# Cosine and sine in PSUM, another bank plan and another order of a pair of heads in a selective-scan layer between two mixture layers

### What is the reference?

```python
# for each head (64 heads, state 128, head dim 8), with x normalised
Bm = rmsnorm(x @ WB.T, Bn_w) + B_bias          # 128 rows per head
Cm = rmsnorm(x @ WC.T, Cn_w) + C_bias
theta_cumsum = jnp.cumsum((x @ Wth.T) * dt[..., None], axis=1)
Bm, Cm = rope(Bm, theta_cumsum), rope(Cm, theta_cumsum)   # cos and sin, 64 angles per head
# over the tokens t
h = alpha[t] * h + beta[t] * outer(B[t-1], x[t-1]) + gamma[t] * outer(B[t], x[t])
y[t] = C[t] @ h
out = (y * silu(x @ Wz.T)) @ Wout.T
```

### What does the change do?

- `cs_sn` (cosine and sine of a pair) was two buffers in SBUF and is one that spans two PSUM banks; the two banks come from those that the transposes and one half of the chunk products (`G`) used. So the sines of a pair are written only after the rotary products of the pair before.
- The transposes and projection 2 take bank 0, projections 0, 1 and 3 all take bank 1. `G` lies in halves of two other banks, and the outputs of two pairs, where four were gathered before, in half a bank (`Y_of`); they are added up every second pair.
- `Y1` and `Y2` become one step that issues their products by turns.
- The norm rows of B and C are placed side by side in 8 rows (28 to 35), and one transfer moves them where two did.
- The order within a turn changes on TensorE, ScalarE, VectorE and SyncE. Theta of pair n+2 is projected in the turn of n. VectorE applies the norms late in the turn, just ahead of the rotary products, and the reciprocal stands behind that. ScalarE makes the sines first, takes the square root early and then touches the sine once, on one element a row.

```diff
-        bank = [ctx.enter_context(nc.psum_tensor(f"bank{i}", [P, SEQ], F32)) for i in range(8)]
+        psum = lambda name, shape: ctx.enter_context(nc.psum_tensor(name, shape, F32))
+        bank = [psum(f"bank{i}", [P, SEQ])[:, :] for i in range(4)]
+        cs_sn = psum("cs_sn", [P, 2, SEQ])
+        bank += [cs_sn[:, i, :] for i in range(2)] + [psum(f"bank{i}", [P, SEQ])[:, :] for i in (6, 7)]
...
-            e.wait_ge(e_bt.sem, e_bt.at(2 * (m - 2)))
...
         def T_act3(e, m, j):
             e.wait_ge(e_nfr.sem, e_nfr.at(m + 1))
-            e.wait_ge(e_t.sem, e_t.at(2 * (m - 1)))
             e.activation(afr[:, :], nfr[:, :], ACT.Abs).then_inc(e_afr.sem, 1)
-            e.activation(cs_sn[j % 2][:, 1, :], nfr[:, :], ACT.Sin, scale=-TWO_PI)
+            e.wait_ge(e_t.sem, e_t.at(2 * m))
+            e.activation(cs_sn[:, 1, :], nfr[:, :], ACT.Sin, scale=-TWO_PI)
             e.wait_ge(e_afr.sem, e_afr.at(m + 1))
-            e.activation(cs_sn[j % 2][:, 0, :], afr[:, :], ACT.Sin, scale=-TWO_PI, bias=half_pi[:, 0:1]).then_inc(e_cs.sem, 1)
-
...
+        by_turns = lambda i: XBANK[i % 2]
+        beside_transposes = lambda i: XBANK[0 if i == 2 else 1]
+
+        def A_pe(e, m, j, cnt, parts=range(4), of=by_turns):
...
-                e.wait_ge(e_X.sem, e_X.at(4 * m + i - 1))
-                split_matmul(e, XBANK[i % 2][:, :], [(pair_w(wb[j % 2], i, k), xpair[k]) for k in range(KD)],
+                if of is by_turns:
+                    e.wait_ge(e_X.sem, e_X.at(4 * m + i - 1))
+                elif i == 2:
+                    e.wait_ge(e_bt.sem, e_bt.at(2 * (m - 3)))
+                else:
+                    e.wait_ge(e_X.sem, e_X.at(4 * m + (0, 1, 0, 2)[i]))
+                split_matmul(e, of(i)[:, :], [(pair_w(wb[j % 2], i, k), xpair[k]) for k in range(KD)],
                              True, True).then_inc(e_pj.sem, 1)
...
-            first = 6 - 2 * (j % 2)
             for eo in range(2):
                 for ty in range(2):
+                    first = 30 - 28 * (1 - ty) - 2 * (j % 2)
...
-            for ty in range(2):
-                rows = stdr[32 * ty:32 * ty + 4, :].rearrange("r (c w) -> r c w", w=32)
-                e.dma_start(rc_in[CL * ty:CL * ty + CL, :], rows).then_inc(a_r1.sem, 16)
+            e.dma_start(rc_in[:, :], stdr[NORM_ROWS, :].rearrange("r (c w) -> r c w", w=32)).then_inc(a_r1.sem, 16)
...
-        def K1_pe(e, p, j, with_F, with_T):
+        G_of = [W[3][:, 0:SEQ // 2], YB[:, SEQ // 2:]]
+
+        def G_pe(e, p, j):
             R = rot[j % 2]
             e.wait_ge(e_R.sem, e_R.at(p + 1))
             e.wait_ge(e_H.sem, e_H.at(p))
+            e.wait_ge(e_M.sem, e_M.at(p))
...
-                            o = dst[CL * (k % 2):CL * (k % 2) + CL, CL * t:CL * t + CL]
+                            o = G_of[a][CL * (k % 2):CL * (k % 2) + CL, CL * t:CL * t + CL]
...
+        def tr_pe(e, p, j, eo):
+            if eo == 0:
+                e.wait_ge(e_R.sem, e_R.at(p + 1))
+            e.wait_ge(e_bt.sem, e_bt.at(2 * p + eo))
+            for t in range(TT):
+                ins = e.transpose(XBANK[0][:, t * P:(t + 1) * P], rot[j % 2][:, eo, t * P:(t + 1) * P], ident[:, :])
+            ins.then_inc(e_bte.sem, 1)
+
...
-        def Y1_pe(e, p, j, yev):
-            if j == 0:
+        def Y_pe(e, p, j, yev):
+            R, y, hist = rot[j % 2], Y_of.rearrange("p (k w) -> p k w", k=NC), st[:, :].rearrange("p (a o d k) -> p o a d k", a=2, o=2, k=NC)
+            c4 = lambda a: a.rearrange("p (c k d) -> p c k d", k=2, d=HP)
+            w = PW * (j % 2)
+            if j % 2 == 0:
                 e.wait_ge(e_yev.sem, e_yev.at(yev))
-            y = YB[:, :].rearrange("p (k w) -> p k w", k=NC)
-            c4 = lambda a: a.rearrange("p (c k d) -> p c k d", k=2, d=HP)
-            for a in range(2):
-                for t in range(TT):
-                    o = y[0:CL, 2 * t:2 * t + 2, PW * j + HP * a:PW * j + HP * a + HP]
+            e.wait_ge(e_H.sem, e_H.at(p + 1))
+            for i in range(2 * (NC - 1)):
+                k, eo = 1 + i // 2, i % 2
+                if i < 2 * TT:
+                    a, t = i // TT, i % TT
+                    o = y[0:CL, 2 * t:2 * t + 2, w + HP * a:w + HP * a + HP]
                     e.matmul(o, m1[:, (a * TT + t) * CL:(a * TT + t + 1) * CL], c4(x1p[j][:, :])[:, a * TT + t],
                              start=True, stop=True)
-
-        def Y2_pe(e, p, j):
-            R, y, hist = rot[j % 2], YB[:, :].rearrange("p (k w) -> p k w", k=NC), st[:, :].rearrange("p (a o d k) -> p o a d k", a=2, o=2, k=NC)
-            c16 = slice(PW * j, PW * j + PW)
-            e.wait_ge(e_H.sem, e_H.at(p + 1))
-            for k in range(1, NC):
-                for eo in range(2):
-                    ins = e.matmul(y[CL:P, k, c16].rearrange("p (a d) -> p a d", a=2), R[:, 2 + eo, CL * k:CL * k + CL], hist[:, eo, :, :, k], start=eo == 0, stop=eo == 1)
+                ins = e.matmul(y[CL:P, k, w:w + PW].rearrange("p (a d) -> p a d", a=2), R[:, 2 + eo, CL * k:CL * k + CL], hist[:, eo, :, :, k], start=eo == 0, stop=eo == 1)
             ins.then_inc(e_Y.sem, 1)
...
-                if T:
-                    T_pe(e, n + 1, j + 1, tc)
-                if Y:
-                    Y1_pe(e, n - 2, (j - 2) % UN, b * NB + it)
-                if A:
-                    A_pe(e, n + 3, j + 3, ac, [0])
                 if SS:
                     ss_pe(e, n + 2, j)
                 if Y:
-                    Y2_pe(e, n - 2, (j - 2) % UN)
+                    Y_pe(e, n - 2, (j - 2) % UN, b * (NP // 2) + it * 2 + (j - 2) // 2)
+                if K:
+                    G_pe(e, p, jp)
+                    tr_pe(e, p, jp, 0)
                 if A:
-                    A_pe(e, n + 3, j + 3, ac, [1])
+                    A_pe(e, n + 3, j + 3, ac, [0], beside_transposes)
                 if last and j == 2:
                     unread(e, SSB[:, :], 8)
                 if last and j >= 2:
                     z_pe(e, b, j - 2)
                 if K:
-                    K1_pe(e, p, jp, True, T)
-                if A:
-                    A_pe(e, n + 3, j + 3, ac, [2])
+                    tr_pe(e, p, jp, 1)
+                if not (last and j >= 2):
+                    T_pe(e, n + 2, j + 2, tc)
...
                 if K:
                     K2_pe(e, p, jp)
                 if A:
-                    A_pe(e, n + 3, j + 3, ac, [3])
+                    A_pe(e, n + 3, j + 3, ac, [1, 2, 3], beside_transposes)
...
+                if not (first and j == 0):
+                    T_act3(e, n, j)
+                if T:
+                    T_act2(e, n + 1, j + 1)
+                if RG:
+                    R_act(e, gm + 1)
+                if K:
+                    K_act(e, p, jp, 0)
                 if A:
-                    e.wait_ge(e_t.sem, e_t.at(2 * n))
-                    A_copy_act(e, n + 3, j + 3, 0)
+                    A_act(e, n + 3, j + 3, [0], beside_transposes)
+                if last and j >= 2:
+                    z_act(e, b, j - 2)
...
+                if K:
+                    K_act(e, p, jp, 1)
                 if T:
                     XP_act(e, n + 1, j + 1, q + 1)
...
-                if RG:
-                    R_act(e, gm + 1)
                 if A:
-                    A_act(e, n + 3, j + 3, [1])
-                if K:
-                    K_act(e, p, jp)
-                if T:
-                    T_act3(e, n + 1, j + 1)
-                if last and j >= 2:
-                    z_act(e, b, j - 2)
-                if A:
-                    A_act(e, n + 3, j + 3, [2, 3])
+                    A_act(e, n + 3, j + 3, [1, 2, 3], beside_transposes)
...
+                    e.wait_ge(e_xcc.sem, e_xcc.at(n + 1))
+                    e.nop(nofuse=True)
                     own_pool(e, n + 1, q + 1)
...
                 if T:
                     T_dve1(e, n + 1, j + 1, b * (NP // 2) + it * 2 + (j + 1) // 2 + 1)
-                F_dve1(e, n, j, b * NB + it + 1)
                 F_dve2(e, n, j, b * (NP // 2) + it * 2 + j // 2 + 1)
                 if T:
                     T_dve2(e, n + 1, j + 1)
-                if j == 1 and not first:
-                    Y_dve(e, n - 2, q - 1 - UN, b * NB + it - 1, n + 1 + T)
+                if gathers(b):
+                    gather_turn_dve(e, b, n, q, it, j)
                 if is_first(b) and not last:
                     wb_low_dve(e, q + 4, j)
                 if is_first(b) and not (last and j >= 1):
                     th_low_dve(e, q + 3, j + 1)
-                early = last and j >= 1
-                if early:
-                    F_dve3(e, n, j, q, [0])
                 if K:
                     K_dve1(e, p, jp)
+                if j % 2 == 1 and not (first and j == 1):
+                    Y_dve(e, n - 2, q - 3, b * (NP // 2) + it * 2 + (j - 3) // 2, n + 1 + T)
+                F_dve1(e, n, j, b * NB + it + 1)
                 if RG:
                     R_dve(e, gm + 1)
-                if gathers(b):
```

(113 more changed lines are left out.)

9 lines of the change are left out of this document (3 added, 6 removed).

### What did one profiled run look like?

How to read it: one execution, slowest core, us unless ns; L and a number is a source line. 1 busy time by engine, 2 the same in 40 slices (tenths; PEclk the granted TensorE clock), 3 DMA queues, 4 the chain that set the end, 5 groups by cost and what they waited for, 6 DMA issues and landing times.

```text
span 3781.9 us, 83686 instructions
## 1 busy us (share of the span) xinstructions
PE 3034.6 (80%) x28752; PEld 2273.3 (60%) x28752; DVE 2574.2 (68%) x3830; ACT 1822.4 (48%) x3680; POOL 1763.3 (47%) x1420
## 2 busy tenths in 40 slices
PE   4239858788888989999868999989899998459583
PEld 3139746566666656666645666666576666349462
DVE  4223224799999579999965899885789998333135
ACT  1016534556665265656416666653666563136341
POOL 3540240455656236666512666662566665330435
PEclk7569978899999999999979999999999999779786
DMA  9537754565555255554405455541554552557564
GB/s 388 173 131 260 233 179 136 168 193 156 187 172 151 63 151 156 153 144 147 108 2 149 149 161 154 156 117 67 169 146 148 160 154 66 201 168 257 176 214 143
DMA packets 311256, 605.56 MB, mean 160 GB/s; under 512 B 59136, under 2 KB 159616, under 8 KB 310016
## 3 DMA queue, kind: packets, MB, share of 16 engines
q1 hardware_dynamic: 286464, 535.67, 45.8%
q0 software_dynamic: 24576, 67.14, 5.6%
HBM read 446.28 MB, written 155.32 MB: 159 GB/s over the span
## 4 chain that ended last, share of the span: by engine, by line
DVE 29%; PE 27%; DMA 15%; issue 13%; another core or an unknown queue 7%; SPq 5%; ACT 2%; POOL 1%; DVEq 1%; POOLq 0%; ACTq 0%
DMA rr_bc<-rr_dram 8%; PE bank L565 7%; DVE xbc L1253 7%; PE bank L578 5%; DVE rot L1277 4%; DVE tmp L1277 4%; DVE xc L1259 3%; PE bank L63 3%; PE bank L556 2%; DMA rc_in<-decay_t 2%; DMA rr_dram<-rc 2%; SPq L1122 2%; DVE st L1375 1%; DMA th_raw<-w_att 1%
## 5 line engine op out<-in xcount | busy, mean ns | idle before, releaser
L63 PE MATMUL bank<-xh,wb 128*128 128x512 f32 x2048 | 717.5, 433 | 39.8 <-ACT sq L1203 35.2
L1285 POOL TENSOR_TENSOR rot<-rot,tmp 128x512 f32<-128x512 f32 x256 | 331.1, 1293 | 579.5 <-DVE tmp L1277 579.5
L1199 ACT ACTIVATE xbc<-bank,norm_w 128x512 f32<-128x512 f32 x512 | 349.6, 683 | 504.6 <-DVE tmp L1277 256.1
L641 DVE TENSOR_TENSOR hh<-sg,bank 128x96 f32<-128x96 f32 x384 | 97.5, 254 | 590.4 <-ACT sg L616 369.1
L1277 DVE SCALAR_TENSOR_TENSOR tmp<-xbc,bias,cs_sn 128x1024 f32<-128x1024 f32 x256 | 468.4, 1830 | 0.0
L1286 POOL TENSOR_TENSOR rot<-rot,tmp 128x512 f32<-128x512 f32 x256 | 442.9, 1730 | 0.0
L63 PEld LDWEIGHTS bank<-xh,wb 128*128 128x128 f32 x2048 | 362.3, 196 | 121.2 <-ACT sq L1203 44.7
L565 PE MATMUL bank<-wgu,xgT 128*128 (+1 forms) x1536 | 340.5, 347 | 109.3 <-issue 65.9
L63 PE MATMUL bank<-xl,wb 128*128 128x512 f32 x1024 | 418.6, 409 | 0.0
L1277 DVE SCALAR_TENSOR_TENSOR rot<-xbc,bias,cs_sn 128x1024 f32<-128x1024 f32 x256 | 393.2, 1536 | 3.9
L1253 DVE TENSOR_TENSOR xbc<-xbc,rr_bc 128x1024 f32<-128x1024 f32 x256 | 355.5, 1427 | 23.4 <-DMA rr_bc<-rr_dram 22.0
(11 more groups left out here) (253 smaller groups left out, 5950.1 us busy)
## 6 DMA issues: line engine op xcount, KB each, us to landing
wb<-watt_dram SPq DMA_DIRECT2D x96, 1024.0 KB
rr_bc<-rr_dram SPq DMA_DIRECT2D x128, 512.0 KB, 6.5
yd<-ys SPq DMA_DIRECT2D x96, 512.0 KB
wd<-w_down SPq DMA_DIRECT2D x384, 96.0 KB
watt_dram<-wb SPq DMA_DIRECT2D x32, 1024.0 KB, 5.4
dt_bc<-row_dram SPq DMA_DIRECT2D x256, 128.0 KB, 2.9
al_bc<-row_dram SPq DMA_DIRECT2D x256, 128.0 KB
xd<-xg SPq DMA_DIRECT2D x12, 2048.0 KB, 23.6
```

Source lines behind the costliest of these rows:

```text
L63: ins = e.matmul(dst, a, m, start=start and c == 0, stop=stop and c == n - 1, skip_group_check=not (start and stop))
L1199: e.activation(xbc[j % 4][:, i, :], XBANK[i % 2][:, :], ACT.Copy, scale=norm_w[:, i:i + 1])
L1285: e.tensor_tensor(R[:, 2 * ty, :], R[:, 2 * ty, :], tmp[:, 2 * ty + 1, :], ALU.subtract)
```

### How long did it take before?

| what | us |
|---|---|
| median of 3 runs (lowest to highest) | 3792.36 (3787.86 to 3793.37) |
| the profiled execution's own time | 3783.67 |
| its span in the profile | 3781.9 |
| TensorE matmul busy (share of the span) | 3034.6 (80%) |
| VectorE busy | 2574.2 (68%) |
| ScalarE busy | 1822.4 (48%) |
| GpSimd busy | 1763.3 (47%) |

### What was expected?

The prediction took TensorE, its number of products unchanged, as the bound, so the gain could not pass its idle 1.0 us a pair. It expected 0.9 us, 128 x 0.9 = 115 us, hence 3677 us, range 3600 to 3775 us.

### Did it help?

The edit cost 3.4% of the run time.

| | us |
|---|---|
| before, median of 8 runs (lowest to highest) | 3792.46 (3787.86 to 3803.5) |
| after, median of 8 runs (lowest to highest) | 3921.36 (3914.88 to 3926.66) |
| ratio after to before, 95% interval | 1.0339 [1.0326, 1.0353] |

A forecast was written before the change was run, and what follows sets the result against it.

The forecast's parts named there:

- all three kinds of scan should show the gain: Loop over pairs of heads, 128 runs: a gain of 0.9 us a pair, 115 us in all, in every kind of scan.
- one wait, that for the norm rows: VectorE's reciprocal waits for the norm rows, 14.1 us in 18 pairs or 0.8 us a pair; this should mostly go.
- 0.9 was forecast: Expected gain of a pair in the loop over pairs of heads: 0.9 us, times 128 is 115 us.
- The rotary products: VectorE's four a pair: 1.40 us estimated for one with cosine and sine in PSUM, saving 1.3 us a pair.
- the transposes no longer wait for theta: TensorE's transposes wait for the next pair's theta, 17.6 us in 18 pairs; theta two pairs ahead frees them.
- VectorE's work: In the loop over pairs, VectorE needs some 14 us a pair after the change.
- TensorE's work at 15.65 us a pair: In the loop over pairs, TensorE's own work is about 15.65 us a pair, its number of products unchanged.
- its idle time, 1.0 us: TensorE idles 1.0 us of a pair's 16.7 us, mostly the transposes' wait for theta; this bounds the gain.
- The other side: Two evictions stall TensorE each pair, as three projections share a bank: 1.0 us net, 3920 us; slower had chance 0.12.

### Why was the prediction wrong?

**The main cause.** The four sequences run as scans 1 to 4; after the change a pair of heads took 22.70 us in scan 1 (18.45 before) and 18.43 in scan 2 (17.19 before). The kernel took 3921.36 us where 3677 was forecast, because on VectorE two steps now wait long ahead of the chunk products, for which TensorE waits in turn: the addition of gathered rows (scans 1 and 2) and the conversion of the weights' low parts (scan 1). The change moved the addition up to there, and it moved the norm step, 2.4 us a pair, from ahead of the two to behind them, so that it no longer fills the time of their waits. With the two steps moved to just ahead of the rotary products, and all else of the change kept, the kernel took 3701.14 us, 0.9741 of before [0.9716, 0.9766]. With the norm step alone put back, it took 3785.14 us. And in the kernel before, the early addition together with the late norm step cost 3.8% (3944.59 us), the early addition alone 0.5%.

**The step that failed.** The prediction summed a pair from 300 us of the fourth scan and wrote that all three kinds of scan should show the gain. It priced what VectorE does and one wait, that for the norm rows, but never asked of the steps that other scans have where in VectorE's list their waits would come to stand; it put them at nothing. Moved behind the chunk products, they give back 4.9 us a pair in scan 1 (22.70 to 17.80) and 2.7 in scan 2 (18.43 to 15.71). The diff showed both lines, the addition moved up and the norm step moved down. What was to be compared were two offsets from the same mark. For one pair of scan 1 in the trace after the change, with the start of VectorE's theta step at 816.36 us as the mark, VectorE reaches the addition 4.7 us on, while GpSimd issues the gather 4.5 us on and the rows land 6.7 us later. That gives a wait of 6.5 us; VectorE's idle time there is 6.63 us.

**Scan 1 has two such waits in a row, and the sum of single runs hides it.** With the addition alone put back scan 1 took 21.98 us a pair instead of 22.70, with the conversion alone moved 19.86, with both 17.80. The first move gains 0.7 us alone and 2.1 us once the other is made. The conversion itself keeps its place in VectorE's list, ahead of the chunk products. It waits for ScalarE's high part, 36.0 us from 700 to 1000 us, where it waited 6.0 us in the kernel before:

```profile
DVE wb L1053 <- ACT wb L1049: 6.0, 4, 2.5
```

Putting the norm step back ahead of it does not end that wait (51.5 us in 300), and in the kernel before, with the addition early, it is not there at all, whether the norm step stands early or late. So the norm step is not what makes it: it comes with the rest of the change. In ScalarE's new order the high part stands behind both copies of the transposes and, for every second pair, behind a table load, which is the likely reason; no run put ScalarE's order back alone. ScalarE's timeline for such a pair after the change (start, us, engine, line):

```profile
801.23 0.60 ACT L1342 ACTIVATE btr<-bank 128x512 f32<-128x512 f32 x1
801.70 0.59 ACT L1310 ACTIVATE x1p<-x,cst 128x64 f32 x2
802.31 1.28 ACT L1485 ACT_TABLE_LOAD   x1
803.61 0.20 ACT L1485 ACTIVATE std<-half_pi 128x1 f32<-128x1 f32 x1
803.72 1.04 ACT L1053 ACTIVATE wb<-keep 128x1024 fp32r<-128x1024 f32 x1
```

VectorE starts the low part at 804.79 us, after 3.71 us of idle time.

**TensorE's clock added to it.** After 3.99 us of idle time ahead of the state products of one pair in scan 1, two 128x512 products took 1.05 us, and some 5 us later, with no idle time between, 0.63 us. TensorE's timeline (the idle time before an entry in brackets):

```profile
830.50 1.88 PE L1367 MATMUL bank<-xwp,btr 128*64 128x16 f32 x32 [3.99 <-DVE sq L1351]
...
833.76 1.05 PE L63 MATMUL bank<-xh,wb 128*128 128x512 f32 x2
...
838.36 0.63 PE L63 MATMUL bank<-xh,wb 128*128 128x512 f32 x2
```

The granted clock was 0.50 (1.2 GHz) from 834 to 836 us and 1.00 (2.4 GHz) from 838.3 to 842 us. From 700 to 1000 us its mean was 0.84 after, 0.95 before and 0.93 with both steps moved. So in this pair the wait of 4 us was followed by a slower run of products as well. How much of the loss that makes was not measured apart.

**What was right, and what was luck.** In the scans without the two steps, a pair fell from 16.83 and 16.84 us to 15.69 and 15.85 us, 1.0 to 1.1 us where 0.9 was forecast. The rotary products fell from 1524 and 1905 ns to 1277 and 1274 ns (1.40 us was forecast), the transposes no longer wait for theta, nor the reciprocal for the norm rows. VectorE's work came to 13.9 us a pair (263.42 of 300 us, times 15.8; some 14 forecast). With both steps moved the kernel took 3701 us, inside the range of the forecast.

But the forecast held TensorE's work at 15.65 us a pair and took the gain from its idle time, 1.0 us. The windows view over 29 pairs of the fourth scan, with the same number of products, shows the reverse (first before, then after):

```profile
core 0: us, PE busy (x) PEld busy (x) DVE busy (x) ACT busy (x) POOL busy (x), PEclk, DMA share, GB/s
...
2687.10:3175.50 488.40, 454.14 (x5311) 331.84 (x5309) 435.38 (x468) 297.81 (x524) 309.27 (x233) 0.97 0.51 148
...
2841.10:3300.80 459.70, 415.20 (x5311) 302.26 (x5309) 404.97 (x488) 299.19 (x541) 270.97 (x230) 0.99 0.55 155
```

TensorE's busy time fell from 15.66 to 14.32 us a pair, and its idle time rose from 1.18 to 1.53. The transposes' wait did go. In its place the sums of squares, which now stand right behind the last projection, wait for ScalarE's squares, 22.8 us from 2900 to 3200 us or 1.2 us a pair, where they waited for nothing before:

```profile
PE bank L1197 <- ACT sq L1208: 22.8, 18, 1.3
```

Most of the fall in busy time is in the products for the outputs, `Y1` and `Y2`, which the change merged into one step that issues them by turns. For one pair they took 1.10 and 1.80 us apart before and 1.81 us together after. TensorE's timeline, two entries before and the first and last two after:

```profile
2693.69 1.10 PE L1386 MATMUL bank<-x1p,sq 128*64 128x16 f32 x16
...
2698.16 1.80 PE L1395 MATMUL bank<-st,rot 128*64 128x16 f32 x28
...
2852.65 0.23 PE L1391 MATMUL bank<-x1p,sq 128*64 128x16 f32 x1
2852.65 0.23 PE L1393 MATMUL bank<-st,rot 128*64 128x16 f32 x1
...
2853.54 0.21 PE L1391 MATMUL bank<-x1p,sq 128*64 128x16 f32 x1
2853.55 0.91 PE L1393 MATMUL bank<-st,rot 128*64 128x16 f32 x13
```

These 1.1 us the forecast had at nothing ("number of products is unchanged"). So that the gain of a pair came out in the forecast size is luck: the idle time was not won. This is read from the traces; no run took the merged step apart again.

**The other side had the right time, but not for its reason.** The forecast's case for a slower kernel said 3920 us, from TensorE waiting for evictions of the one bank that three projections share. In 300 us of the fourth scan that wait is 5.8 us, 0.3 us a pair:

```profile
L63 PEld LDWEIGHTS bank<-xh,wb 128*128 128x128 f32 x304 | 52.7, 188 | 14.6 <-ACT sq L1208 5.8
```

TensorE's larger wait for ScalarE, the 1.2 us a pair at the sums of squares told above, stands in the same scan, which became faster. And the plan of banks and TensorE's order are the same with both steps moved, at 3701 us.

**What stays open.** The four scans between their first and last marks account for 104 of the 138 us between the two profiled spans. The rest lies at the ends of the scans: from the last mark of scan 1 to its last output VectorE took 22.8 us before and 32.9 us after. It is 32.1 us with both steps moved too, and all the ends together then take some 38 us more than before, so the two steps are not the reason; which part of the change is the reason was not tried. Nor was it tried why scan 1 still takes 2 us a pair more than scan 2 with both steps moved, or why the norm step's late place, which gains 0.4 to 0.5 us a pair of scans 3 and 4 in the kernel before, costs 0.3 to 0.5 us in the kernel after (15.36 and 15.33 us a pair with the norm step put back).

### What carries over to other kernels?

When the order within an in-order engine's list changes, write down for every step that waits on another engine or a transfer when it is reached and when its releaser is done, counted from the same mark, and do it for each variant of the loop; to take a step away from ahead of a wait can cost as much as to move the waiting step up. Read a steady stretch of each kind of iteration before scaling one to all. Where two waits stand in a row, undo them together as well as one by one: each alone can look small. And where a gain comes out in the forecast size, compare the engine's busy and idle time over the same number of iterations before you call the mechanism right.

### What did the runs show of the hardware?

The rotary products took 1524 and 1905 ns on the mean with cosine and sine in SBUF, and 1277 and 1274 ns with them in PSUM; GpSimd's sums beside them (L1286 before, L1284 after) fell from 1730 to 1282 ns on the mean of the run. The longer times did not vanish. The chunk-decay operation, two inputs in SBUF, took 1211 ns before and 1867 ns after, now that GpSimd's sums and its index copy run beside it. So of 4 x 0.44 = 1.8 us a pair, 0.7 us came back elsewhere.

The Trainium skill, page SBUF — State Buffer, section Who interferes with whom, says that a VectorE instruction with two SBUF inputs contends with a GpSimd instruction that reads SBUF, and one with at most one SBUF input, outside the two-port modes, does not. The trace agrees, with 1.27 us for the rotary products with one operand in PSUM and 1.87 us for the decay operation that took over the overlap.

The gathers of 128 rows took between 2.7 and 7.6 us from issue to landing in the run after the change, with a median of 3.1 us over all of them and 4.8 us from 1500 to 1800 us, in scan 2.
